# Gates carried in the sorted rows, and last sums over flat memory in sixteen parts from two arrays of results

## The edit

The gates are written into two more columns of each sorted row, so `gate_of` goes and a row has 132 numbers, not 130. In the expert stage VectorE works out the gate that belongs to the tile's expert (two more small operations) and multiplies by it as it takes the result out of PSUM, in two operations of 128 x 128 instead of one copy of 128 x 256. `token_y` holds all first results and then all second results; `kept` is a flat array of tokens. The last sums take each array as flat memory, 128 partitions of 12,608 numbers, in sixteen parts of 788 columns: two loads, two additions and one store for each part, with six parts loaded ahead. `kept` comes in sixteen loads, one every fourth tile, and is stored by two transfers for each image, not one.

```diff
-RESULTS = range(16)
-ROW = D + 2
+ROW = D + 4
+CHUNKS = 16
+CHUNK = TOKENS * D // P // CHUNKS
+RESULTS = range(6)
...
+        def results(b, k):
+            room, n = (buf_a, buf_b, buf_c)[b % 3], b // 3 * 2 + k
+            return room[:, n * CHUNK:(n + 1) * CHUNK]
+
+        def chunk_of(a, c):
+            return a.rearrange("(p f) -> p f", p=P)[:, c * CHUNK:(c + 1) * CHUNK]
...
-        kept = nc.dram_tensor("kept", (B, P, 2 * D), F32, kind="Internal").ap()
+        kept = nc.dram_tensor("kept", (TOKENS, D), F32, kind="Internal").ap()
...
             def keep(n, s):
-                sp.dma_start(kept[bass.ds(n, 1), :, :].rearrange("o p d -> p (o d)"),
-                             h[s][:, :, :].rearrange("p t d -> p (t d)")).then_inc(kept_stored[s], 16)
+                for t, (t0, m) in enumerate(TILES):
+                    sp.dma_start(kept[bass.ds(n * NTOK + t0, m), :], h[s][0:m, t, :]).then_inc(kept_stored[s], 16)
...
-            def load_results(n, b):
-                for t, (t0, m) in enumerate(TILES):
-                    first = (n * NTOK + t0) * 2
-                    sp.dma_start(results(b)[0:m, t, :, :], token_y[first:first + 2 * m, :].rearrange(
-                        "(p k) d -> p k d", k=2)).then_inc(results_loaded[b], 16)
+            def load_results(c, b):
+                for k in range(2):
+                    sp.dma_start(results(b, k), chunk_of(token_y[k * TOKENS:(k + 1) * TOKENS, :].rearrange(
+                        "n d -> (n d)"), c)).then_inc(results_loaded[b], 16)
...
-            for n in range(B):
-                expert_gelu(n + 1, n % 2)
-                act.dma_start(sums_of(n), kept[n:n + 1, :, :].rearrange("o p (t d) -> p (o t) d", t=2)
-                              ).then_inc(sums_loaded, 16)
+            for c in range(CHUNKS):
+                for n in range(4 * c, 4 * c + 4):
+                    expert_gelu(n + 1, n % 2)
+                act.dma_start(sums_of(c), chunk_of(kept[:, :].rearrange("n d -> (n d)"), c)).then_inc(sums_loaded, 16)
...
-            for n in range(B):
-                act.wait_ge(summed_up, n + 1)
-                for t, (t0, m) in enumerate(TILES):
-                    act.dma_start(out[n:n + 1, t0:t0 + m, :].rearrange("o t d -> t (o d)"),
-                                  sums_of(n)[0:m, t, :]).then_inc(out_stored[t], 16)
+            for c in range(CHUNKS):
+                act.wait_ge(summed_up, c + 1)
+                act.dma_start(chunk_of(out[:, :, :].rearrange("b n d -> (b n d)"), c), sums_of(c)
+                              ).then_inc(out_stored, 16)
...
                 def places(l, s, b):
...
-                    v.tensor_copy(gate_of[:, bass.ds(lap.image(s, b, PICKS), PICKS)],
-                                  gate[s][:, :, :].rearrange("p t k -> p (t k)"))
+                    v.tensor_copy(yn[s][:, :, D + 2:D + 4], gate[s][:, :, :])
...
             def keep_y(i, b, links):
-                v.tensor_scalar(other[b][:, :], xin(b)[:, :, D + 1], tile_ef[:, bass.ds(i, 1)], None,
-                                ALU.not_equal).then_inc(indexed, 1)
+                first, e = xin(b)[:, :, D + 1], tile_ef[:, bass.ds(i, 1)]
+                v.scalar_tensor_tensor(gate_here[b][:, :], first, e, xin(b)[:, :, D + 2], ALU.is_equal, ALU.mult)
+                v.tensor_scalar(other[b][:, :], first, e, float(TOKENS), ALU.not_equal, ALU.mult).then_inc(indexed, 1)
                 dve.wait_ge(indexed, links + 1)
-                v.scalar_tensor_tensor(place_f[b][:, :], xin(b)[:, :, D], 2.0, other[b][:, :], ALU.mult,
-                                       ALU.add).then_inc(indexed, 1)
+                v.tensor_tensor(gate_here[b][:, :], gate_here[b][:, :], xin(b)[:, :, D + 3], ALU.max)
+                v.tensor_tensor(place_f[b][:, :], xin(b)[:, :, D], other[b][:, :], ALU.add).then_inc(indexed, 1)
                 dve.wait_ge(indexed, links + 2)
                 v.tensor_copy(place_i[b][:, :], place_f[b][:, :]).then_inc(indexed, 1)
                 dve.wait_ge(ex_down, i + 1)
-                v.tensor_copy(yout(b), psum[:, 6 + b % 2, 0:TS].rearrange("p (t d) -> p t d", t=2)).then_inc(y_ready, 1)
+                for t in range(2):
+                    last = v.tensor_scalar(yout(b)[:, t, :], psum[:, 6 + b % 2, t * D:(t + 1) * D],
+                                           gate_here[b][:, t:t + 1], None, ALU.mult)
+                last.then_inc(y_ready, 1)
...
-            for n in range(B):
-                b = n % len(RESULTS)
-                dve.wait_ge(results_loaded[b], 32 * (n // len(RESULTS) + 1))
-                for k in range(2):
-                    for t, (_, m) in enumerate(TILES):
-                        if k == 1:
-                            dve.wait_ge(first_added, 2 * n + t + 1)
-                        c = n * PICKS + 2 * t + k
-                        last = v.scalar_tensor_tensor(sums_of(n)[0:m, t, :], results(b)[0:m, t, k, :],
-                                                      gate_of[0:m, c:c + 1], sums_of(n)[0:m, t, :], ALU.mult, ALU.add)
-                        if k == 0:
-                            last.then_inc(first_added, 1)
-                last.then_inc(summed_up, 1)
+            for c in range(CHUNKS):
+                b = c % len(RESULTS)
+                dve.wait_ge(results_loaded[b], 32 * (c // len(RESULTS) + 1))
+                v.tensor_tensor(sums_of(c), results(b, 0), sums_of(c), ALU.add).then_inc(first_added, 1)
+                dve.wait_ge(first_added, c + 1)
+                v.tensor_tensor(sums_of(c), results(b, 1), sums_of(c), ALU.add).then_inc(summed_up, 1)
```

More of the change, by code:

```diff
@@ L251, in build @@
         bases = sb("bases", [P, EXPERTS])
-        gate_of = sb("gate_of", [P, B * PICKS])
         counts = sb("counts", [P, EXPERTS])
@@ L258, in build @@
         other = [sb(f"other{b}", [P, 2]) for b in range(4)]
+        gate_here = [sb(f"gate_here{b}", [P, 2]) for b in range(4)]
         place_f = [sb(f"place_f{b}", [P, 2]) for b in range(4)]
@@ L342, in yout, with sums_of @@
         def yout(b):
[L343 to L353, removed]
-            else:
[L355 to L360, removed]
+            return buf_c[:, 8 * ROW + b * TS:8 * ROW + (b + 1) * TS].rearrange("p (t d) -> p t d", t=2)
+        def results(b, k):
[3 more added lines that the diff above has]
+            return a.rearrange("(p f) -> p f", p=P)[:, c * CHUNK:(c + 1) * CHUNK]
+        def sums_of(c):
+            each = 2 * HEADS * NPAD // CHUNK
+            if c < each * len(ends_last):
+                room, n = prob[ends_last[c // each]][:, :], c % each
+            else:
+                room, n = work[c - each * len(ends_last)][:, :, :].rearrange("p a n -> p (a n)"), 0
+            return room[:, n * CHUNK:(n + 1) * CHUNK]
         def spare(first, n, m):
@@ L439, in build @@
         summed_up = sem("summed_up")
-        out_stored = [sem(f"out_stored_t{t}") for t in range(2)]
+        out_stored = sem("out_stored")
         rows_cleared = sem("rows_cleared")
@@ L536, in _ @@
                 sp.wait_ge(down_loaded[b], 16 * (MOE_TILES // 2 + 1))
-            for n in range(B):
-                if n >= len(RESULTS):
-                    sp.wait_ge(summed_up, n - len(RESULTS) + 1)
-                load_results(n, n % len(RESULTS))
+            for c in range(CHUNKS):
+                if c >= len(RESULTS):
+                    sp.wait_ge(summed_up, c - len(RESULTS) + 1)
+                load_results(c, c % len(RESULTS))
             for s in SLOTS:
@@ L876, in start @@
                     lap.wait(tensor_done[s], TENSOR, ("embed_turn", l), b)
-                    lap.wait(kept_stored[s], 16, 16, b + 1)
+                    lap.wait(kept_stored[s], 32, 32, b + 1)
                     for t, (_, m) in enumerate(TILES):
@@ L989, in _ @@
             for s in SLOTS:
-                act.wait_ge(kept_stored[s], 16 * images_of(s))
-            for n in range(B):
-                expert_gelu(n + 1, n % 2)
-                act.dma_start(sums_of(n), kept[n:n + 1, :, :].rearrange("o p (t d) -> p (o t) d", t=2)
-                              ).then_inc(sums_loaded, 16)
-            with act.Fori(B // 4, MOE_TILES // 4) as j:
+                act.wait_ge(kept_stored[s], 32 * images_of(s))
+            for c in range(CHUNKS):
+                for n in range(4 * c, 4 * c + 4):
+                    expert_gelu(n + 1, n % 2)
+                act.dma_start(sums_of(c), chunk_of(kept[:, :].rearrange("n d -> (n d)"), c)).then_inc(sums_loaded, 16)
+            with act.Fori(CHUNKS, MOE_TILES // 4) as j:
                 for b in range(4):
                     expert_gelu(act.snap(j * 4 + (b + 1)), b % 2)
-            for n in range(B):
-                act.wait_ge(summed_up, n + 1)
-                for t, (t0, m) in enumerate(TILES):
-                    act.dma_start(out[n:n + 1, t0:t0 + m, :].rearrange("o t d -> t (o d)"),
-                                  sums_of(n)[0:m, t, :]).then_inc(out_stored[t], 16)
-            for t in range(2):
```

(24 more changed lines are left out.)

## The computation

```python
logits = t @ router_w
probs = softmax(logits)
vals, idx = top_k(probs, 2)
gates = vals / sum(vals)
out = zeros_like(t)
for e in range(8):
    ge = gates_dense[:, e:e + 1]            # 0 unless e is one of the token's two experts
    out = out + ge * (gelu(t @ w1[e]) @ w2[e])
result = h + (h_attn + out)                 # h + h_attn is "kept" in the kernel
```

## Baseline

| what | value |
|---|---|
| median time of 3 runs | 5078.18 us (5075.86 to 5079.89) |
| the profiled execution's own time | 5078.83 us |
| its span in the trace | 5077.1 us |
| TensorE busy, share of the span | 87% |
| VectorE busy, share of the span | 65% |
| DMA, mean over the span | 45 GB/s |
| expert tiles end (last scatter issued) | 4940.4 us |
| first load of the last sums | 4941.71 us |

### Profiler output for the unedited kernel

How to read it: one execution, slowest core, us unless ns; L and a number is a source line. 1 busy time by engine, 2 the same in 40 slices (tenths; PEclk the granted TensorE clock), 3 DMA queues, 4 the chain that set the end, 5 groups by cost and what they waited for, 6 DMA issues and landing times.

```text
span 5077.1 us, 161499 instructions
## 1 busy us (share of the span) xinstructions
PE 4411.5 (87%) x56844; PEld 3459.9 (68%) x56844; DVE 3305.1 (65%) x10973; ACT 3557.9 (70%) x7155; POOL 2312.4 (46%) x5717
## 2 busy tenths in 40 slices
PE   4799999999998998998998999999999998769980
PEld 3567767776776776776776776777677776559980
DVE  3477767776776776776776776777677776433335
ACT  3688878887887887887887887888788887422220
POOL 2244444444544444444544444445444444335550
PEclk7899999999999999999999999999999999779995
DMA  5001111111111112111111111111111110038874
GB/s 92 1 14 26 26 27 26 25 26 27 23 22 24 26 26 27 26 25 27 23 23 24 26 26 27 26 25 26 23 22 24 26 26 7 7 96 243 227 202 141
DMA packets 265504, 227.09 MB, mean 45 GB/s; under 512 B 28957, under 2 KB 243872, under 8 KB 264448
## 3 DMA queue, kind: packets, MB, share of 16 engines
q1 hardware_dynamic: 220016, 174.42, 19.4%
q0 software_dynamic: 19200, 26.22, 1.8%
q10 hardware_dynamic: 25488, 16.05, 1.1%
HBM read 174.37 MB, written 43.31 MB: 43 GB/s over the span
## 4 chain that ended last, share of the span: by engine, by line
PE 34%; issue 27%; ACT 15%; POOL 13%; DVE 7%; DMA 1%; SPq 1%; POOLq 1%; ACTq 0%; DVEq 0%
PE psum L675 10%; PE psum L642 6%; POOL sorted_x L1127 4%; ACT prob L914 4%; PE psum L711 4%; PE psum L666 4%; POOL token_y L1182 3%; PE psum L569 3%; DVE neg_max L1265 3%; POOL rstd L1058 2%; ACT yn L871 2%; ACT qk L898 2%; PE psum L637 2%; ACT L914 2%; ACT L921 1%
## 5 line engine op out<-in xcount | busy, mean ns | idle before, releaser
L1265 DVE TENSOR_REDUCE neg_max<-psum 69x4 fp32r<-69x788 f32 (+2 forms) x1280 | 1169.7, 942 | 416.6 <-PE psum L642 397.2
L914 ACT ACTIVATE prob<-psum 128x788 f32<-128x788 f32 (+2 forms) x1280 | 933.4, 775 | 272.0 <-PE psum L666 269.7
L1053 POOL TENSOR_TENSOR ve<-mv,eps 128x2 f32<-128x2 f32 x704 | 137.4, 195 | 1425.3 <-DVE mv L1250 1423.8
L666 PE MATMUL psum<-qk 32*128 32x197 f32 (+2 forms) x10240 | 587.2, 345 | 182.0 <-ACT prob L914 93.4
L642 PE MATMUL psum<-qk 32*128 32x197 f32 (+1 forms) x10240 | 588.7, 344 | 79.9 <-ACT qk L898 36.4
L871 ACT ACTIVATE yn<-h,nbias,rstd 128x128 f32<-128x128 f32 (+1 forms) x1280 | 547.1, 489 | 138.3 <-POOL nbias L1068 137.9
L666 PEld LDWEIGHTS psum<-qk 32*128 32x128 f32 (+1 forms) x10240 | 382.0, 166 | 345.1 <-issue 92.8
L1058 POOL TENSOR_TENSOR rstd<-ve,mhalf 128x2 f32<-128x2 f32 x832 | 581.0, 698 | 55.4
L1280 DVE RECIPROCAL yT<-psum 128x197 f32<-128x197 f32 x320 | 444.9, 1390 | 197.9 <-PE psum L675 197.9
L642 PEld LDWEIGHTS psum<-qk 32*128 32x128 f32 (+1 forms) x10240 | 382.2, 163 | 227.0 <-issue 66.5
L675 PE MATMUL psum<-prob,vpad 69*32 69x197 f32 (+2 forms) x10240 | 485.3, 327 | 7.1 <-issue 6.5
(11 more groups left out here) (215 smaller groups left out, 8761.6 us busy)
## 6 DMA issues: line engine op xcount, KB each, us to landing
prob<-w SPq DMA_DIRECT2D x221, 256.0 KB, 3.1
prob<-x SPq DMA_DIRECT2D x192, 196.0 KB, 5.9
prob<-x SPq DMA_DIRECT2D x192, 189.0 KB, 7.0
prob<-sorted_x SPq DMA_DIRECT2D x112, 130.0 KB, 2.2
kept<-h SPq DMA_DIRECT2D x64, 128.0 KB, 6.5
prob<-token_y SPq DMA_DIRECT2D x64, 128.0 KB
prob<-kept ACTq DMA_DIRECT2D x36, 128.0 KB
prob<-token_y SPq DMA_DIRECT2D x64, 69.0 KB
```

The costliest lines, as they stand in the source:

```text
L666: last = mm(strip_bank(name, l, j)[0:m, a, first:NTOK], qk[s][strip, 1, a, t0:t0 + m], qk[s][strip, 0, a, first:NTOK], start=True, stop=True)
L914: run(prob_of(s, t)[0:m, 4 * half:4 * half + 4, first:NTOK], heads_in(f"scores{t}", l, half)[0:m, :, first:NTOK], ACT.Exp, scale=SCALE).th ...
L1265: v.tensor_reduce(neg_max[s][0:m, t, first:first + 2 * STRIP].rearrange("p (j a x) -> p j a x", a=2, x=HD)[:, :, :, 0], heads_in(f"rows{t} ...
```

## Timing with the edit

The edit saved 1.5% of the run time.

The kernel after takes 5001.02 us, median of four runs (4993.19 to 5005.72), against 5079.03 us of the kernel before (four runs, 5075.86 to 5081.46). The ratio is 0.9845, 95% interval 0.9828 to 0.9862: faster by 1.5%, about 78 us.

The account below looks back on a forecast made before the run. It took the last sums as bound by transfer count, then by bytes: 64 us of transfers plus some 6 us of start and end, about 70 instead of 135.4 us; nothing elsewhere. Forecast 5012 us, range 4993 to 5032 us.

Parts of the forecast that it names:

- where the gain would be: Last sums: the stretch would last about 70 us instead of 135.4 us; no gain counted for expert tiles or tower.
- bytes would be the limit afterwards: Last sums: 32 loads need only 30 us of issuing, so moving 19.37 MB, 64 us, becomes the limit.
- the reason given for the old pace: Last sums before: bound by the number of transfers, not bytes; 128 loads issued in 121.70 us, 0.95 us each.
- the rate of bytes: Last sums: 304 GB/s as before, so 19.37 MB takes 64 us, perhaps less with pieces of 3 KB.
- the start and the end of the stretch: Last sums: the first landing and the last addition and store, some 6 us by estimate.
- nothing counted for the expert tiles: Expert tiles: bound by TensorE; about half a microsecond more VectorE per tile hides, bursty loads carry fewer bytes; 0 us.
- its way to a slower end: Expert tiles: longer eviction or bursts delay TensorE 0.75 us in each of 108 tiles, 81 us, giving 5093 us; slower 0.04.
- VectorE's longer work: Expert tiles: splitting the 0.42 us copy and two small operations add about half a microsecond per tile, which hides.

## Afterwards

### Why the prediction was right, and where it was wrong

**The main cause.** The kernel before waited in its last sums for transfers of 69 rows, which ran on three of the sixteen DMA engines. The packets show it: 19 short ones for each image's two transfers, 16 for the one of 128 rows and 3 for the one of 69. The engines' share fell to 0.21 in between, and for 36% of the time just three packets were in flight. Loading 80 rows instead of 69, and changing nothing else, took the kernel before from 5079.5 to 5030.9 us, and the last sums from 135.4 to 89.9 us. Cutting the memory flat over 128 partitions has no such transfer left: the last sums take 52.6 us, which makes the kernel 78 us faster (5001.02 against 5079.03 us). Of the 82.8 us won in the last sums, the even loads alone bring 45.5. The flat memory in as many loads as before, 128, and 64 stores brings 66.2; taking it in 32 loads and 16 stores brings the last 16.6 us, by longer pieces or by fewer issues, which no run parts.

This is what the Trainium skill states in "DMA: Bandwidth & Descriptors", section "Why a DMA increments its semaphore by 16 and not by 1": a transfer from these queues is split over the largest number of engines, at most 16, that divides the slowest dimension (of those longer than 1) of both sides. The traces agree for every size seen here: 128, 80 and 64 rows gave 16 short packets, 69 gave 3 and 5 gave 5.

**Right: where the gain would be, and that bytes would be the limit afterwards.** The prediction gave the last sums about 70 us and the kernel 5012 us, with a range of 4993 to 5032 us; 5001 us lies within it. After the change the DMA engines are 94% busy over the stretch, so bytes do limit it.

**Wrong: the reason given for the old pace.** The prediction divided 121.70 us of issuing by 128 loads and called 0.95 us the cost of a transfer, so that the stretch was "bound by the number of transfers". With 128 loads of 128 rows each, cut from the flat memory, the issuing took 63.4 us and the kernel 5013.4 us, not 5079. The trace of before already spoke against a fixed cost: issues of 1.43 and 0.51 us in turn, and 0.74 us for the first two together. A mean of issue times is not a cost when the queue is pushed back. A real cost of issuing exists, but it was 0.38 to 0.5 us: with 192 stores, none of them of 69 rows, the last 30 were issued 0.48 us apart while the engines were 0.26 busy. The predicted time came out near because both reasons lead to the same stretch after the change, one bound by bytes. That the number held is in part luck: with the wrong reason, and with two misses that went opposite ways, 17 us too much for the last sums and 4.6 us not counted for the expert tiles.

**Mis-sized: the rate of bytes.** The prediction took 304 GB/s from the stretch before, and said that pieces of 3 KB might do better. They moved 404 GB/s. Of the 17 us by which the stretch was shorter than forecast, 14 are this: measured by the DMA engines' own work, 47.2% of 135.4 us, or 64 us, fell to 94.3% of 52.6 us, or 50 us. The other 3 are the start and the end of the stretch, put at some 6 us. That longer pieces are cheaper shows in the stores, the same 6.46 MB each time: they took the engines 21.9 us (16.2% of 135.4) in pieces of 512 bytes, 20.0 us (28.9% of 69.3) in pieces of 788 and 16.2 us (30.7% of 52.7) in pieces of 3,152. With 788-byte pieces loads and stores together moved 300 GB/s, but the issuing of 128 loads, 63.4 us, may have held that rate down too.

The Trainium skill, in "DMA: Bandwidth & Descriptors", section "Where 436 GB/s comes from", gives 435 GB/s as the ceiling of the sixteen ports. The 404 GB/s measured here, loads and stores together, stay just below it. The section also says that the HBM side, at some 358 GB/s, is what binds transfers between HBM and SBUF; the measurement passes that figure, with one core at work.

**Wrong by a little: nothing counted for the expert tiles.** They lost 4.6 us, 413.3 to 418.0 us. The prediction named a longer eviction or bursts of loads as its way to a slower end, at 81 us. VectorE's longer work was hidden, as forecast. The loads of 394 KB (KiB, the prediction's 403 KB) every fourth tile were not, although they carry fewer bytes in all: an expert's weights took 4.0 us from issue to landing instead of 3.1 us (medians, 4600 to 4700 us), and TensorE, busy throughout before, idled 2.6 us between 4550 and 4750 us. With the kept rows in 64 loads, one with each tile, and VectorE's work the same, the weights landed after 3.0 us and the tiles took 413.8 us.

**Not forecast: that VectorE was next in line.** With the old layout and even loads VectorE worked without a break through the last 58 images, 1.05 us for each (4946.39 to 5007.4 us), which is 67 us for all 64. Adding whole columns takes it 32 x 0.98 = 31 us, so the flat layout also removed a limit that stood close behind the first one. The issuing of 128 loads stood there too: 62.1 us with even loads, against 33.0 us for the 32 loads after, waits for room included.

### What to carry to other kernels

Look at the row count of every transfer on a critical stretch: 69 rows ran on three engines, 80 on sixteen, and more bytes were faster. When DMA engines are half busy and a queue issues slowly, see whether the first issues were quick and whether the engines' share swings within a period, before calling it a cost for each transfer. Few large parts are worth having where only transfers run (404 against 300 GB/s here, with pieces four times as long and a quarter of the issues), but beside a stage that lives on small loads arriving in time, the same bytes in smaller transfers disturb less.

### What was not expected of the hardware

- A store of 5 rows left 5 short packets and one of 64 rows 16, so even a small remainder is spread as its own size allows.
- Issuing a transfer took 0.48 us of a queue's time while the engines were 0.26 busy, so cutting 128 stores into 192 cost 11 us more than the even spread gave back.
- The stages ahead of the change shift from one execution to the next: the first tile's turn began at 4526.05 us in the trace of before and at 4519.41 us in that with 80-token loads, whose code is the same up to there. Stretches are therefore compared here by their lengths, and not by where they end.
